# Start of a four-layer attention and expert kernel: SyncE loads x, constants and context, ScalarE loads the small weights, and each engine waits for what it reads first

## What was changed

Only the beginning and its waits change; no computation does.

- SyncE issues x, constants and context, and then at once `wg`, `wu`, `wd` and the rest of x. The 18 small weights go out from ScalarE, ahead of everything else in its stream: four that layer 0's attention reads (`first_loaded`), then fourteen (`w_loaded`). The constants have a semaphore of their own (`const_loaded`).
- PE waits for the constants, POOL's four memsets and DVE's one; for the first four weights ahead of `project0`, and for the other fourteen ahead of `route` (s = 15). It has no wait for x of its own left.
- DVE waits for x and POOL's memsets, then starts the moments; `next_row` is copied at s = 3, behind `normalize`; it waits for the fourteen weights at s = 15.
- POOL waits for its memsets and the constants.
- ACT waits for nothing at the start; it waits for the first four weights ahead of reading `project0`'s result, and for the fourteen at s = 10, where it now scales the query biases. The first reader of those, in layer 1, waits for a semaphore `scaled`.

```diff
@@ sync
             sp.dma_start(x[:, 0, :, :], ...).then_inc(x_loaded, 16)
-            sp.dma_start(const[:, :], d["const"]).then_inc(w_loaded, 16)
+            sp.dma_start(const[:, :], d["const"]).then_inc(const_loaded, 16)
             sp.dma_start(ctxT2[0:C, 0, :], d["ctxT"][0]).then_inc(ctx_loaded, 16)
-            small = [(wv0[:, :], "wv0"), (wt0[0:C, :], "wt0"), ..., (wo[:, :, :], "wo")]
-            for dst, name in small:
-                sp.dma_start(dst, d[name]).then_inc(w_loaded, 16)
-            for dst, name in ((ab2[:, :], "ab2"), (bo[:, :, :], "bo"), (br3[:, :], "br3")):
-                sp.dma_start(dst, d[name].partition_broadcast(P)).then_inc(w_loaded, 16)
             sp.dma_start(wg[:, :, :], d["wg0"]).then_inc(rest_loaded, 16)
-        W0_DMAS = 16 * (1 + 15 + 3)
+        FIRST_DMAS, W_DMAS = 16 * 4, 16 * (11 + 3)
@@ tensor
-            pe.wait_ge(w_loaded, W0_DMAS)
-            pe.wait_ge(x_loaded, 16)
+            pe.wait_ge(const_loaded, 16)
             pe.wait_ge(consts, 4)
-            pe.wait_ge(started, 2)
+            pe.wait_ge(started, 1)
@@ project0
                 if g:
                     pe.wait_ge(gateT_done.sem, gateT_done.at(0, g - 1, 1))
+                else:
+                    pe.wait_ge(first_loaded, FIRST_DMAS)
@@ layer0 of tensor
                 if s == 15:
+                    if g == 0:
+                        pe.wait_ge(w_loaded, W_DMAS)
                     route(0, g)
@@ scalar
-            act.wait_ge(w_loaded, W0_DMAS)
-            for K in (1, 2, 3):
-                ...
-            ins.then_inc(started, 1)
-            act.wait_ge(started, 2)
+            first = [(wv0[:, :], "wv0"), (bv0[:, :], "bv0"), (wt0[0:C, :], "wt0"), (wt0[C:C + 1, :], "bt0")]
+            for dst, name in first:
+                act.dma_start(dst, d[name]).then_inc(first_loaded, 16)
+            others = [(wr[:, :, :], "wr"), (aw1[:, :], "aw1"), ..., (wo[:, :, :], "wo")]
+            for dst, name in others:
+                act.dma_start(dst, d[name]).then_inc(w_loaded, 16)
+            for dst, name in ((ab2[:, :], "ab2"), (bo[:, :, :], "bo"), (br3[:, :], "br3")):
+                act.dma_start(dst, d[name].partition_broadcast(P)).then_inc(w_loaded, 16)
+            def scale_queries():
+                act.wait_ge(w_loaded, W_DMAS)
+                ...
+                ins.then_inc(scaled, 1)
@@ read_rows0
                 act.wait_ge(proj[0].sem, proj[0].at(0, g, 1))
+                if g == 0:
+                    act.wait_ge(first_loaded, FIRST_DMAS)
@@ read_queries1
+                if g == 0:
+                    act.wait_ge(scaled, 1)
@@ layer0 of scalar
+                if g == 0 and s == 10:
+                    scale_queries()
@@ vector
             dve.memset(ctxT2[C:C + 1, :, :], 1.0).then_inc(started, 1)
-            dve.wait_ge(started, 2)
-            dve.wait_ge(w_loaded, W0_DMAS)
             dve.wait_ge(x_loaded, 16)
             dve.wait_ge(consts, 4)
-            dve.tensor_copy(next_row[:, :], list_start)
@@ layer0 of vector
+                if g == 0 and s == 3:
+                    dve.wait_ge(const_loaded, 16)
+                    dve.tensor_copy(next_row[:, :], list_start)
+                if g == 0 and s == 15:
+                    dve.wait_ge(w_loaded, W_DMAS)
@@ gpsimd
             pool.wait_ge(consts, 4)
-            pool.wait_ge(w_loaded, W0_DMAS)
-            pool.wait_ge(x_loaded, 16)
+            pool.wait_ge(const_loaded, 16)
```

More of the change, by code:

```diff
@@ L366, in build @@
         started = semaphore("started")
+        const_loaded = semaphore("const_loaded")
+        first_loaded = semaphore("first_loaded")
         w_loaded = semaphore("w_loaded")
+        scaled = semaphore("scaled")
         shared_loaded = semaphore("shared_loaded")
@@ L1185, in _ @@
         def _(act):
-            act.wait_ge(w_loaded, W0_DMAS)
-            for K in (1, 2, 3):
-                scale = float(P) ** -0.5 if K == 1 else float(HD) ** -0.5
-                ins = act.activation(bqs[:, K - 1:K], bq[:, K - 1:K], ACT.Copy, scale=scale)
-            ins.then_inc(started, 1)
-            act.wait_ge(started, 2)
+            first = [(wv0[:, :], "wv0"), (bv0[:, :], "bv0"), (wt0[0:C, :], "wt0"), (wt0[C:C + 1, :], "bt0")]
+            for dst, name in first:
+                act.dma_start(dst, d[name]).then_inc(first_loaded, 16)
+            others = [(wr[:, :, :], "wr"), (aw1[:, :], "aw1"), (ab1[:, :], "ab1"), (aw2[:, :], "aw2"),
+                      (bq[:, :], "bq"), (wq[:, :, :], "wq"),
+                      (wk[0:C, :, :], "wk"), (wk[C:C + 1, :, :], "bk"),
+                      (wv[0:C, :, :], "wv"), (wv[C:C + 1, :, :], "bv"), (wo[:, :, :], "wo")]
+            for dst, name in others:
[4 more added lines that the diff above has]
+                act.wait_ge(w_loaded, W_DMAS)
+                for K in (1, 2, 3):
+                    scale = float(P) ** -0.5 if K == 1 else float(HD) ** -0.5
+                    ins = act.activation(bqs[:, K - 1:K], bq[:, K - 1:K], ACT.Copy, scale=scale)
+                ins.then_inc(scaled, 1)
             def evacuate_norm(K, g, w):
```

## The computation

```python
x = x + cosine_attention(layernorm(x), ctx, Wv, bv, Wt, bt)          # layer 0
x = x + eight_experts_all(layernorm(x), router, actor, gate, up, down)
x = x + attention(layernorm(x), ctx, ...)                            # layer 1, 1 head
x = x + top2_experts(layernorm(x), ...)
x = x + attention(layernorm(x), ctx, ...)                            # layer 2, 16 heads
x = x + top2_and_shared_experts(layernorm(x), ...)
x = x + attention(layernorm(x), ctx, ...)                            # layer 3, 16 heads
x = x + top2_experts(layernorm(x), ...)
```

## Baseline

| what | us |
|---|---|
| median of 3 runs | 2032.22 |
| lowest and highest of them | 2013.1 and 2037.21 |
| span of the profiled execution, first to last instruction | 2018.8 |
| PE busy in that span | 1760.4 |
| DVE, ACT and POOL busy | 1304.4, 921.6 and 779.9 |

### One profiled run, no edit

How to read it: one execution, slowest core, us unless ns; L and a number is a source line. 1 busy time by engine, 2 the same in 40 slices (tenths; PEclk the granted TensorE clock), 3 DMA queues, 4 the chain that set the end, 5 groups by cost and what they waited for, 6 DMA issues and landing times. The chain is left out here.

```text
span 2018.8 us, 35857 instructions
## 1 busy us (share of the span) xinstructions
PE 1760.4 (87%) x10982; PEld 1366.0 (68%) x10982; DVE 1304.4 (65%) x3574; ACT 921.6 (46%) x3205; POOL 779.9 (39%) x803
## 2 busy tenths in 40 slices
PE   3899999999999999788897998899999998887874
PEld 1577677676777798756575787677777785654663
DVE  2567776677868643256677687677777777666653
ACT  1222222222222232377765565545555567776621
POOL 1455556465565521323242222322313324244344
PEclk9899999899999999899898999989999999998987
DMA  5605122520610198643105363166324355462766
GB/s 156 223 5 173 49 73 76 182 109 9 145 64 16 33 340 270 218 125 112 56 26 191 117 223 103 41 237 231 109 94 141 107 185 148 126 175 66 204 191 198
DMA packets 171307, 269.70 MB, mean 134 GB/s; under 512 B 24364, under 2 KB 103662, under 8 KB 170862
## 3 DMA queue, kind: packets, MB, share of 16 engines
q1 hardware_dynamic: 148894, 237.69, 36.4%
q0 software_dynamic: 12288, 25.19, 4.1%
q10 hardware_dynamic: 9936, 4.53, 0.8%
HBM read 202.44 MB, written 82.91 MB: 141 GB/s over the span
## 5 line engine op out<-in xcount | busy, mean ns | idle before, releaser
L1901 POOL DMA_INDIRECT list<-xn,pos x192 | 191.3, 997 | 331.6 <-DVE pos L1595 188.6
L1971 POOL TENSOR_TENSOR hid<-tg,uc 128x512 f32<-128x512 f32 x168 | 217.8, 1297 | 227.4 <-DVE tg L1684 226.1
L1255 ACT ACTIVATE probT<-B 128x512 f32<-128x512 f32 x256 | 158.5, 619 | 209.5 <-PE B L880 209.3
L1303 ACT ACTIVATE tg<-up 128x512 f32<-128x512 f32 x168 | 100.3, 597 | 297.3 <-PE up L994 288.3
L1003 PEld LDWEIGHTS Y<-wd,hid 128*128 128x128 f32 x1344 | 179.8, 195 | 72.3 <-issue 44.3
L1249 ACT ACTIVATE prob<-up,nmax 128x128 f32<-128x128 f32 x588 | 209.6, 390 | 3.0 <-DVE nmax L1446 2.9
L1681 DVE TENSOR_TENSOR uc<-up,ytmp 128x512 f32<-128x512 f32 x168 | 115.0, 685 | 140.3 <-PE up L994 123.5
L994 PE MATMUL up<-x2T,wg 128*128 128x512 f32 x336 | 200.5, 680 | 2.7 <-DVE tg L1684 2.7
L1788 DVE COPY xsT<-Y 128x128 f32<-128x128 f32 x262 | 75.2, 287 | 194.1 <-PE Y L1036 193.7
L1003 PE MATMUL Y<-wd,hid 128*128 128x128 f32 x1344 | 180.8, 278 | 5.7 <-DVE x L1689 5.6
L994 PE MATMUL up<-x2T,wu 128*128 128x512 f32 x336 | 179.4, 616 | 0.0
(11 more groups left out here) (243 smaller groups left out, 3950.0 us busy)
## 6 DMA issues: line engine op xcount, KB each, us to landing
w_tile<-wt SPq DMA_DIRECT2D x46, 768.0 KB, 6.5
list<-w_tile SPq DMA_DIRECT2D x21, 1536.0 KB, 14.2
w_tile<-wt SPq DMA_DIRECT2D x45, 512.0 KB, 4.8
w_tile<-wt SPq DMA_DIRECT2D x55, 321.0 KB, 3.7
wg<-list SPq DMA_DIRECT2D x262, 64.0 KB, 3.7
wd<-wt SPq DMA_DIRECT2D x20, 768.0 KB, 6.8
list<-wu SPq DMA_DIRECT2D x193, 64.0 KB
wd<-wt SPq DMA_DIRECT2D x16, 512.0 KB, 5.1
```

The lines of the kernel that those rows point to most:

```text
L1255: act.activation(probT[:, (2 * r + i) % 4, :, :], B4[:, :, :], ACT.Copy).then_inc(probT_done.sem, 1)
L1901: pool.indirect_dma_start(out=list_to(K, g)[:, :], in_=xn2[:, t, :], in_offset=None, out_offset=bass.IndirectOffsetOnAxis(ap=pos[:, g, s, ...
L1971: pool.tensor_tensor(hid[:, n % HRING, :], tg[:, n % 2, :], uc[:, n % 2, :], ALU.mult)\
```

## Forecast, written ahead of the run

The prediction took the start to be bound by waits for the 18 small loads, ahead of one chain through the engines. Terms 14.0 − 0.3 − 0.4 − 0.5 = 12.8 us, so 2032.2 − 12.8 = 2019.4 us; range 1999.1 to 2032.5.

## Timing with the edit

New time over old: 0.9941, so faster.

| | before | changed |
|---|---|---|
| median of 13 runs, us | 2034.41 | 2020.23 |
| lowest and highest | 2013.1 and 2043.75 | 2009.12 and 2027.19 |
| ratio, 95% interval | | 0.9941, 0.9913 to 0.9969 |
| profiled execution's span, us | 2018.8 | 2023.5 |
| its mean granted clock | 0.950 | 0.936 |

A forecast was written before the change was run, and what follows sets the result against it.

The forecast's parts named there:

- DVE's start: First moments wait only for x and POOL's memsets: at most 14.0 us earlier, less 0.3 for sharing engines, 13.7.
- ACT's start: ACT issues 18 transfers before copying the first transposes: done at 10.0, wanted at 10.2; cost 0.4 us, bounds 0 to 4.6.
- `first_loaded`: Four first weights, needed by PE right behind the copy wanted at 10.2: cost 0, hidden by the layer norm.
- `w_loaded` and the query scales: Fourteen small weights, needed at 33 by PE's router and ACT's scaling at s = 10: no cost if landed before 33.
- The large loads: Rest of the large loads ahead of the first experts' product: landing at 37.6, needed at 37.1, cost 0.5 us.
- The sum: At the first experts' product and from there on: 14.0 − 0.3 − 0.4 − 0.5 = 12.8 us earlier.
- The carry to the end: After the first experts' product the 12.8 us lead stays, since SyncE's later loads wait for PE's progress.
- The large loads do become a join: Rival: PE stands ahead of the first experts' product for large loads; gain 4.7 to 10 us, middle 7; chance 0.20.
- ACT late: Rival: ACT is late with its 18 issues at the start, price up to 4.6 us, leaving 8.6; chance 0.08.
- The clock's rival: Rival: lower granted clock over the run takes the gain back, 0.01 less costing 18.5 us; 2041.6 us; chance 0.13.

The follow-up runs named there:

- the last experiment: Changed kernel with ScalarE's table load first, each small load waited for where it is read, and the product waiting only for gate and up weights: ratio 0.9910.
- the waits-alone run: Changed kernel's waits kept, but SyncE issues all 18 small weights in their old place and ScalarE none: ratio 0.9979.
- the late start: Changed kernel with one wait more, DVE waiting for all large loads ahead of the first moments: ratio 1.0111, 22.5 us slower than before.
- the second measurement: The changed kernel itself measured again with 12 new runs, nothing altered: ratio 0.9943, median 2020.84 us.

## Afterwards

### Why the prediction was right

*DVE's start.* Forecast 4.8 us, measured 4.86; x landed 3.2 us after its issue instead of 3.0 beside the other queue, within the 0.3 taken.

*ACT's start.* The place was right and the term too small: 0.4 forecast, 2.0 measured (11.66 of 13.64 left). What was mis-sized is the price of an issue. I took SyncE's 0.444 us each, from a time when no other engine issued; ScalarE's took 0.56 (10.16 for 18) while SyncE issued too. The table load, which the sum had in either place, is not the reason. With SyncE held back they took 0.46. The bounds, up to 4.6, held it.

*`first_loaded`.* "Cost 0, hidden by the layer norm" was right: by the trace's record of that semaphore the four loads have landed at 5.2 us in the changed kernel (5.6 in its second trace), well ahead of the copy wanted at 10.2. What I had not seen is how little kept it so. The four are issued from 0.74 to 2.91, just ahead of `wg` at 3.05; in the last experiment they go out 1.2 us later and land at 12.2, and the projection waits.

*`w_loaded` and the query scales.* Needed by 33 (35 in the event), landed by 20.4. Right, with 15 us to spare.

*The large loads.* Forecast landing 37.6, measured 38.8, cost 0.5 forecast. Two errors partly cancel: the rest landed at 45.2 in the old order (the trace's record of `rest_loaded` before, and the product's wait in the waits-alone run), not at 43, where I had read the fall of the DMA share; and it moved forward by 6.4 us, not 5.4. The rule of the Trainium skill that the prediction names ("DMA: Bandwidth & Descriptors", section "Issuing engines are not separate DMA queues") has a second issuing engine save only the time to issue. The trace agrees: 6.4 us is less than the 8.0 by which `wg` is issued earlier.

*The sum* put the large loads' term behind the chain as the chain would then arrive, at 37.1, and so took the later of the two, which is the right form. Both came later: the chain at 38.8, 1.7 us behind its forecast, and the loads at 38.8, 1.2 behind theirs. Side by side, the two misses cost once: 13.64 − 2.0 − 0.1 = 11.5 at the product, against 12.8. That the chain was no later than the loads, so that ScalarE's miss cost next to nothing more, is luck. In the time it is 12.0 (6.3 to 17.7) against 12.8, which the measurement can't tell apart.

*The carry to the end* held: the late start shows it at 20 us, the contexts' issues show it, between 6.9 and 14.3 us, up to 1606 us.

*The rivals.* The large loads do become a join, 0 to 2 us behind the chain, but the gain isn't the 4.7 to 10 of this rival; the waits alone come near that, with a lead of 4.35. ACT late happened at 2.0 of its 4.6. The clock's rival showed only in single executions: the profiled one had 0.014 less clock than that before and was 4.7 us longer with a lead of 12. Over the 25 runs of the changed kernel, 0.01 of mean granted clock goes with 14.4 us (straight line through time against clock, correlation −0.83); I had put 18.5 as the most. The change itself doesn't move the clock: in the second measurement the median of the mean granted clock is 0.939 over the 25 runs before and 0.9385 over the 12 changed ones.

### What to carry to other kernels

A wait for everything at the start hides two different costs: the first reader's lateness and, behind it, the next join that nobody has reached early yet. Before moving loads to a second engine, date that join (let one engine wait for it alone, as the late start does), and let each reader wait for its own loads. On the issuing engine, put ahead of its first real work only what is read first, early enough to go out before the large loads: the four weights landed at 5.2 us when they were issued just ahead of them, and at 12 when 1.2 us later, since then each short packet waits for a long one.

### What the runs showed that I had not expected

- ScalarE's 18 issues took 9.5 to 10.2 us beside SyncE's large loads and 8.2 without, single ones 1.00 and 1.37 us against 0.65 and 0.45.
- Two queues share the engines packet for packet, not byte for byte: 165 packets of 9.7 KB against 164 of 0.16 KB in 4 us. So loads of 25 and 1.2 KB, issued by 7.1 us beside the large ones of the other queue, landed at 16 to 18.

Two executions of one kernel differ in the start by 1.6 us at the same 16 small products (3.54 and 1.92 us). A microsecond from the slower one, by stretch (PE, PEld, DVE, ACT, POOL busy, granted clock, DMA share, GB/s):

```profile
18.00:19.00 1.00, 1.00 (x6) 1.00 (x6) 0.00 (x0) 0.00 (x0) 0.00 (x0) 1.00 0.59 136
```

and three from the faster one:

```profile
17.00:18.00 1.00, 1.00 (x10) 1.00 (x10) 0.00 (x0) 0.00 (x0) 0.00 (x0) 1.00 0.59 135
18.00:19.00 1.00, 1.00 (x9) 1.00 (x10) 0.07 (x1) 0.00 (x0) 0.00 (x0) 0.92 0.59 119
19.00:20.00 1.00, 1.00 (x6) 1.00 (x6) 0.10 (x1) 0.00 (x0) 0.82 (x1) 0.50 0.60 122
```

The granted clock reads 1.00 (2.4 GHz) beside six products in a microsecond and beside ten, and goes to 0.50 (1.2 GHz) as the last of the fast ones ends, at 18.9 us. So in this stretch the column doesn't tell how fast the products ran. The second projection, just ahead of them, was already faster (1.75 us against 1.92).
